# A switched-head feed-forward block: one query-key product per head instead of two projections per step, and gates for two tiles at once

### Which function is being tuned?

```python
def _L1_ffn_ref(x, q_w, k_w, v_w, o_w, sel_v_w, sel_o_w, route_scale):
    H, E, P, K = (8, 8, 128, 2)
    SCALE = 1.0 / np.sqrt(P)
    ...
    gate_v = _get_sel_gate(x, sel_v_w, rs)    # sigmoid, two best of 8 experts, divided by their sum, times rs
    gate_o = _get_sel_gate(x, sel_o_w, rs)
    q = jnp.einsum('bsd,hpd->bhsp', x, q_w.reshape(H, P, D))
    k = jnp.einsum('bsd,hpd->bhsp', x, k_w.reshape(H, P, D))
    xv = jnp.einsum('bsd,hedp->bshep', x, v_w.reshape(H, E, D, P))
    v = jnp.einsum('bshep,bshe->bhsp', xv, gate_v)
    att = jax.nn.softmax(jnp.einsum('bhqp,bhkp->bhqk', q, k) * SCALE, axis=-1)
    ctx = jnp.einsum('bhqk,bhkp->bqhp', att, v)
    weighted = ctx[:, :, :, None, :] * gate_o[..., None]
    out = jnp.einsum('bshep,hepd->bsd', weighted, o_w.reshape(H, E, P, D))
    return out
```

### Which lines change?

The layer norm gets a part behind it: TensorE turns the query and key weights of each head, VectorE copies them out, TensorE multiplies them head by head, and VectorE copies the product (8 x 128x128) over the room of the key weights. A step then makes one projection with the product in place of two, and the scores are made from it and a copy of the normed tokens (`xs`), which GpSimd makes once per tile. ScalarE copies 128 columns per step in place of 256. The gates are made for the two tiles of a body at once, in the body's first eight steps, on tiles twice as wide; only the last multiplication is done for each tile by itself (in steps 7 and 15).

```diff
+class HeadProducts:
+    Q_AT, K_AT, M_AT = (6, 7), (0, 1), (6, 7)
...
+    def tensor(self, pe, kept):
+        nc, st = self.nc, self.st
+        pe.wait_ge(self.w_in, 32)
+        for half in range(2):
+            for w, banks in ((self.qw, self.Q_AT), (self.kw, self.K_AT)):
+                for k in range(4):
+                    h = 4 * half + k
+                    mm = nc.tensor.transpose(st.psum[:, banks[half], PT * k:PT * (k + 1)],
+                                             w[:, FP * h:FP * (h + 1)], st.ident)
+            mm.then_inc(self.w_turned, 1)
+        for half in range(2):
+            pe.wait_ge(self.w_kept, 2 * half + 2)
+            for k in range(4):
+                h = 4 * half + k
+                mm = nc.tensor.matmul(st.psum[:, self.M_AT[half], D * k:D * (k + 1)],
+                                      self.turned_w[:, 0, PT * h:PT * (h + 1)],
+                                      self.turned_w[:, 1, PT * h:PT * (h + 1)], start=True, stop=True)
+            mm.then_inc(self.m_done, 1)
+
+    def vector(self, dve):
+        nc, st = self.nc, self.st
+        for half in range(2):
+            dve.wait_ge(self.w_turned, half + 1)
+            if half == 0:
+                nc.vector.tensor_copy(self.xs[:, 0], st.xnT_flat[:, 0:PT]).then_inc(self.xs_put, 1)
+            for a, banks in ((0, self.Q_AT), (1, self.K_AT)):
+                nc.vector.tensor_copy(self.turned_w[:, a, 512 * half:512 * (half + 1)], st.psum[:, banks[half], :]
+                                      ).then_inc(self.w_kept, 1)
+        for half in range(2):
+            dve.wait_ge(self.m_done, half + 1)
+            nc.vector.tensor_copy(self.product[:, 512 * half:512 * (half + 1)], st.psum[:, self.M_AT[half], :]
+                                  ).then_inc(self.m_kept, 1)
...
-        layer_norm(nc, st, "n5", stats_made=True, loads=load_weights, on_group=logits, on_scalar=probabilities)
+        layer_norm(nc, st, "n5", stats_made=True, loads=load_weights, on_group=logits, on_scalar=probabilities,
+                   behind=heads_of)
...
-        GATE_STEPS = 19
-        GATE_PARTS = {0: (0,), 2: (1,), 3: (2,), 5: (3,), 6: (4,), 7: (5,)}
+        prob_of, picked, choice, cand = (
+            st.qT[:, 2 * RH * FE * k:2 * RH * FE * (k + 1)].rearrange("p (a e) -> p a e", e=FE) for k in range(4))
+        GATE_STEPS = 20
+        GATE_PARTS = {0: (0,), 2: (1,), 3: (2,), 4: (3,), 5: (4,), 6: (5,), 7: (6,), 15: (7,)}
...  TensorE, the step
-                            xt = st.xnT_flat[:, bass.ds((2 * i + k // FH) * PT, PT)]
-                            nc.tensor.matmul(psum[:, QK_BANK, 0:PT], qw[:, FP * h:FP * (h + 1)], xt,
-                                             start=True, stop=True)
-                            nc.tensor.matmul(psum[:, QK_BANK, PT:2 * PT], kw[:, FP * h:FP * (h + 1)], xt,
+                            if h == 0:
+                                pe.wait_ge(heads_of.xs_put, 2 * i + k // FH + 1)
+                            nc.tensor.matmul(psum[:, QK_BANK, 0:PT], product[:, D * h:D * (h + 1)], xs[:, k // FH],
                                              start=True, stop=True).then_inc(qk_done, 1)
...
-                                                      qk[:, c, 0, L * b:L * (b + 1)], qk[:, c, 1, L * b:L * (b + 1)],
+                                                      qk[:, c, L * b:L * (b + 1)], xs[:, par, L * b:L * (b + 1)],
...  ScalarE, the step
-                                act.wait_ge(gate_step, GATE_STEPS * (t + 1))
+                                act.wait_ge(gate_step, GATE_STEPS * i + GATE_STEPS - 1 if k < 2 * FH and (k - VL) // FH == 0
+                                            else GATE_STEPS * (i - 1) + GATE_STEPS)
...
-                            nc.scalar.activation(qk[:, k % 2].rearrange("p a t -> p (a t)"),
-                                                 psum[:, QK_BANK, 0:2 * PT], ACT.Copy).then_inc(qk_kept, 1)
+                            nc.scalar.activation(qk[:, k % 2], psum[:, QK_BANK, 0:PT], ACT.Copy).then_inc(qk_kept, 1)
...  GpSimd, the step
+                        if k % FH == XL and is_live(i, k, XL - FH):
+                            t = 2 * i + k // FH + 1
+                            wait_count(pool, s_done, FH * (t - 1))
+                            nc.gpsimd.tensor_copy(xs[:, (k // FH + 1) % 2], xnT_room[:, bass.ds(t * PT, PT)]
+                                                  ).then_inc(heads_of.xs_put, 1)
...  VectorE, the step
-                            for part in GATE_PARTS.get(k % FH, ()):
-                                make_gates(2 * i + k // FH, k // FH, part)
+                            for part in GATE_PARTS.get(k, ()):
+                                make_gates(i, part)
```

More of the change, by code:

```diff
@@ L1681, in rope_self_attention, with __init__, gpsimd @@
         clear_counts(nc, sems)
+class HeadProducts:
+    Q_AT, K_AT, M_AT = (6, 7), (0, 1), (6, 7)
+    def __init__(self, nc, st, qw, kw, turned_w, product, w_in, xs, sem):
+        self.nc, self.st, self.qw, self.kw, self.turned_w, self.product = nc, st, qw, kw, turned_w, product
+        self.w_in, self.xs = w_in, xs
+        self.w_turned, self.w_kept, self.m_done, self.m_kept, self.xs_put = map(sem, (
+            "w_turned", "w_kept", "m_done", "m_kept", "xs_put"))
+    def gpsimd(self, pool, kept):
+        pass
+    def tensor(self, pe, kept):
[29 more added lines that the diff above has]
+                                  ).then_inc(self.m_kept, 1)
 def switch_head_ffn(nc, st):
@@ L1741, in probabilities @@
                 nc.scalar.activation(routing[:, 512 * k:512 * (k + 1)], psum[:, LOGIT_BANK + k, :], ACT.Sigmoid)
-        layer_norm(nc, st, "n5", stats_made=True, loads=load_weights, on_group=logits, on_scalar=probabilities)
+        scaled = sb("scaled", [PT, 2, FE, FP])
+        xs = sb("xs", [PT, 2, PT])
+        xnT_room = st.xnT_pad[:].rearrange("p b l -> p (b l)")
+        product = st.qT[:, FH * FP:2 * FH * FP]
+        heads_of = HeadProducts(nc, st, qw, kw, scaled[:].rearrange("p a e q -> p a (e q)"), product, w_in, xs, sem)
+        layer_norm(nc, st, "n5", stats_made=True, loads=load_weights, on_group=logits, on_scalar=probabilities,
+                   behind=heads_of)
         xs_hi = sb("xs_hi", [PT, 2, PT], F32R)
         xs_lo = sb("xs_lo", [PT, 2, PT], F32R)
-        qk = sb("qk", [PT, 2, 2, PT])
+        qk = sb("qk", [PT, 2, PT])
         pT = sb("pT", [PT, FH, L])
@@ L1753, in switch_head_ffn @@
         inv = sb("inv", [PT, FH])
-        scaled = sb("scaled", [PT, 2, FE, FP])
         half = st.spare_consts[:, 0:4 * FP].rearrange("p (k d) -> p k d", k=4)
@@ L1761, in switch_head_ffn @@
         pair = sb("pair", [PT, 2, D])
-        choice = sel[:].rearrange("p (a e) -> p a e", e=FE)
         RH = 2 * FH
[L1764 to L1770, removed]
-        GATE_STEPS = 19
-        GATE_PARTS = {0: (0,), 2: (1,), 3: (2,), 5: (3,), 6: (4,), 7: (5,)}
+        prob_of, picked, choice, cand = (
+            st.qT[:, 2 * RH * FE * k:2 * RH * FE * (k + 1)].rearrange("p (a e) -> p a e", e=FE) for k in range(4))
+        best = sb("best", [PT, 2, 2 * RH])
+        first = sb("first", [PT, 2 * RH])
+        weight = sb("weight", [PT, 2 * RH])
+        GATE_STEPS = 20
+        GATE_PARTS = {0: (0,), 2: (1,), 3: (2,), 4: (3,), 5: (4,), 6: (5,), 7: (6,), 15: (7,)}
         gate_step = sem("gate_step")
@@ L1836, in step @@
                             if isinstance(i, int) and i == 0 and k == 0:
-                                pe.wait_ge(w_in, 32)
-                            xt = st.xnT_flat[:, bass.ds((2 * i + k // FH) * PT, PT)]
-                            nc.tensor.matmul(psum[:, QK_BANK, 0:PT], qw[:, FP * h:FP * (h + 1)], xt,
-                                             start=True, stop=True)
-                            nc.tensor.matmul(psum[:, QK_BANK, PT:2 * PT], kw[:, FP * h:FP * (h + 1)], xt,
+                                pe.wait_ge(heads_of.m_kept, 2)
+                            if h == 0:
+                                pe.wait_ge(heads_of.xs_put, 2 * i + k // FH + 1)
+                            nc.tensor.matmul(psum[:, QK_BANK, 0:PT], product[:, D * h:D * (h + 1)], xs[:, k // FH],
                                              start=True, stop=True).then_inc(qk_done, 1)
@@ L1948, in _, with make_gates @@
                 over_k = lambda a: a.unsqueeze(2).broadcast_to([PT, FH, L])
[L1949 to L1955, removed]
+                over_e = lambda a: a.unsqueeze(2).broadcast_to([PT, a.shape[1], FE])
+                rank = cst["rank8"].unsqueeze(1).broadcast_to([PT, 2 * RH, FE])
+                def make_gates(pair, part):
+                    done = [GATE_STEPS * pair + (0, 4, 7, 10, 13, 16, 18, 19)[part]]
                     def stepped(instruction):
@@ L1964, in make_gates @@
                         stepped(nc.vector.tensor_copy(prob_of.rearrange("p a e -> p (a e)"),
-                                                      routing[:, bass.ds(t * 2 * HE, 2 * HE)]))
```

(11 more changed lines are left out.)

### What did one profiled run look like?

The page is one execution under the profiler, slowest core; times in us unless marked ns, Lnnn a source line. Parts: engine busy times, 40 slices in busy tenths (PEclk is TensorE's granted clock), DMA queues, the critical chain, the costliest instruction groups (busy, mean ns, idle before and its releaser), DMA issues. The chain is left out here.

```text
span 1666.6 us, 35965 instructions
## 1 busy us (share of the span) xinstructions
PE 1458.3 (88%) x10148; PEld 1070.5 (64%) x10148; DVE 1202.9 (72%) x2957; ACT 878.1 (53%) x2756; POOL 677.9 (41%) x885
## 2 busy tenths in 40 slices
PE   2899999877699978999999845658999999999998
PEld 1455555467599866777777412246777777777775
DVE  5598989887100036888888667857888889788888
ACT  1355555422133325666666322348777677667665
POOL 0255554400300042333333375306666556556564
PEclk8899999987899989999999865558999999999999
DMA  2121211021345321222222000033000000000000
GB/s 80 61 64 63 63 63 61 31 70 45 130 151 155 121 72 53 59 60 58 59 57 58 7 1 0 0 114 115 3 3 4 2 2 4 2 2 2 4 2 4
DMA packets 102379, 79.38 MB, mean 48 GB/s; under 512 B 9860, under 2 KB 98648, under 8 KB 102168
## 3 DMA queue, kind: packets, MB, share of 16 engines
q1 hardware_dynamic: 81142, 57.35, 12.1%
q10 hardware_dynamic: 19618, 18.00, 3.2%
q0 software_dynamic: 1536, 3.15, 0.7%
HBM read 48.71 MB, written 12.78 MB: 37 GB/s over the span
## 5 line engine op out<-in xcount | busy, mean ns | idle before, releaser
L1889 ACT ACTIVATE f_scaled<-psum,f_gate 128x128 f32<-128x128 f32 x1024 | 279.6, 389 | 63.1 <-DVE f_gate L2008 33.0
L2042 DVE SCALAR_TENSOR_TENSOR f_acc<-psum,f_gate,f_acc 128x128 f32<-128x128 f32 x960 | 259.5, 342 | 34.6 <-PE psum L1789 33.7
L1935 POOL TENSOR_TENSOR consts<-f_scaled 128x512 f32<-128x512 f32 x128 | 166.3, 1300 | 201.6 <-ACT f_scaled L1889 199.6
L1421 ACT ACTIVATE d_prob<-d_prob,d_ntop 128x257 f32<-128x257 f32 x256 | 128.1, 502 | 106.4 <-DVE d_ntop L1359 104.1
L1287 PE MATMUL psum<-ctx_all,d_qbd 128*128 (+1 forms) x512 | 127.9, 394 | 7.0 <-DMA d_mask_rows<-mask_dram 6.0
L555 PE MATMUL psum<-a_qbd,a_kT 128*128 128x512 f32 x256 | 124.6, 609 | 0.8 <-ACT a_kT L653 0.7
L1354 DVE TENSOR_TENSOR d_prob<-psum,d_mask_rows 128x514 f32<-128x514 f32 x128 | 88.2, 689 | 48.7 <-PE psum L1287 48.3
L1787 PE MATMUL psum<-f_w_hi,f_xs_lo 128*128 128x512 f32 x256 | 115.2, 450 | 4.5 <-ACT f_scaled L1889 3.9
L1787 PE MATMUL psum<-f_w_hi,f_cT_lo 128*128 128x512 f32 x256 | 115.2, 450 | 1.2 <-DVE f_acc L2042 0.8
L1287 PEld LDWEIGHTS psum<-ctx_all,d_qbd 128*128 128x128 f32 x512 | 93.9, 193 | 28.4 <-issue 9.3
L670 ACT ACTIVATE a_prob<-a_prob 128x1024 f32<-128x1024 f32 x64 | 67.6, 1057 | 77.5 <-DVE a_prob L621 77.4
(11 more groups left out here) (301 smaller groups left out, 3402.3 us busy)
## 6 DMA issues: line engine op xcount, KB each, us to landing
ctx_all<-a_ctxT ACTq DMA_DIRECT2D x64, 129.5 KB, 2.0
p_ctxT<-ctx_all SPq DMA_DIRECT2D x64, 129.5 KB, 2.0
d_mask_rows<-mask_dram SPq DMA_DIRECT2D x64, 128.5 KB
a_ctx_in<-in_ctx SPq DMA_DIRECT2D x64, 128.0 KB, 2.1
v_dram<-p_v ACTq DMA_DIRECT2D x64, 128.0 KB, 2.3
c_w<-in_L_ffn_W SPq DMA_DIRECT2D x32, 256.0 KB
d_v<-v_dram SPq DMA_DIRECT2D x64, 128.0 KB
wall<-in_L_ffn_v_w SPq DMA_DIRECT2D x4, 512.0 KB, 4.1
```

The lines of the kernel that those rows point to most:

```text
L1421: ins = nc.scalar.activation(prob[:, j % 2, g, :], prob[:, j % 2, g, :], ACT.Exp, bias=ntop[:, j % 2, g:g + 1], accum_out=total[:, j % 2, ...
L1889: a = nc.scalar.activation(scaled[:, (k - VL) % 2, e, :], psum[:, V_BANK + f, FP * (e % 4):FP * (e % 4 + 1)], ACT.Copy, scale=gate[:, (k - ...
L1935: nc.gpsimd.tensor_tensor(half, scaled[:, c, 0:4, :], scaled[:, c, 4:8, :], ALU.add).then_inc(v_half, 1)
L2042: ins = nc.vector.scalar_tensor_tensor(acc[:, e % 4], part, g, acc[:, e % 4], ALU.mult, ALU.add)
```

### How long did it take before?

| what | before |
|---|---|
| median of three runs | 1664.08 us |
| profiled execution, its span | 1666.6 us |
| block's steps | about 1105 us to the end |
| busy from 1200 to 1600 us: TensorE, VectorE, ScalarE, GpSimd | 383.47, 340.13, 286.48, 240.50 us |
| granted TensorE clock from 1200 to 1600 us | 0.99 |
| the same from 1100 to 1120 and 1120 to 1140 us | 0.64, 0.59 |
| DMA from 1120 to 1140 us, from 1200 to 1600 us | 146 GB/s, 3 GB/s |

### What happened to the run time?

Faster: a run takes 0.61% less time than it did.

The change takes the median from 1664.09 us (1663.52 to 1670.35, four runs) to 1655.34 us (1653.95 to 1661.20, four runs): 0.9939 of the time before in the comparison of the runs, with a 95% interval of 0.9918 to 0.9960 (the quotient of the two medians is 0.9947). The medians differ by 8.75 us. The forecast was 1640 us, 24 us less, with a range of 1626 to 1655 us.

The account below looks back on a forecast made before the run. TensorE was taken to pace the steps, VectorE to be the next limit. Odd-tile steps 12 us, their start stalls 14 and even tiles perhaps 4 make 30 us saved, against 5 lost at the start: 1640 us, 1626 to 1655.

Parts of the forecast that it names:

- One projection less saves 0.22 us in every step that TensorE paces: TensorE's steps without a tile end, 3.85 us each: 0.22 us less; 112 of 128 counted, 25 us where VectorE keeps up.
- The start is held back by 5 us by the chain of transposes, copies and products: Where the routing sigmoids run: the product's mostly serial work delays the block's end and the weight stream by 5 us.
- Wide gates save VectorE some 4 us of work per pair of tiles: VectorE's gates: about 2 us per pair from wider operations, about as much again from small operations made once.
- The odd tile gives back 3.8 us (1.8 for the projections, 2 of a stall of some 3 at its start): Odd tiles: 0.22 us per step, 12 us in all; start stall of some 3 us shrinks by 2, 14 us in seven pairs.
- The loop's end keeps its stall: End of the loop's body: the stall there stays, so no gain was counted.
- VectorE, made late by the bunched gates, holds the even tile's steps near 3.9 us, and even tiles still save some 4 us in all: Even tiles, where all gates now fall: VectorE holds steps near 3.9 us; perhaps 4 us still saved.
- an opposite side: Bunched gates delay whole even tiles, 3 us more per pair, odd tiles give little: about 1672 us; chance of slower 0.06.

### Why the forecast of 1640 us was too low

The main cause: the change makes the gates of two tiles at once, in groups of wide VectorE operations, and places the third group in the step in which VectorE also adds up the tile that ends. Two operations of that group run beside additions of GpSimd there and take 1.32 and 0.83 us in place of 0.42. So VectorE is late with the low half of the split context, which TensorE's next context product waits for. TensorE idles 2.35 us once per body of 16 steps, and in five of the loop's seven bodies the next step begins at a granted clock of about half and takes 5.1 to 5.3 us in place of 3.64. These two steps of a body together lose 3.9 us against the pace.

Two runs show it. With that gate group moved one step later, and the small group behind it by one too, the kernel took 1632.54 us, 0.9794 of the time before, where the change as it is has 0.9939: 1.4%, 24 us, hung on its place. With the group left where it is and GpSimd's additions cut to 4 of 128 columns the kernel took 1635.93 us, 0.9812 of the time before, and the two steps lost 1.3 us. So the crowded step without GpSimd's hold costs 1.3 of the 3.9 us; the other 2.6 us are GpSimd's hold on the two operations and the lower clock behind the longer wait.

- **One projection less saves 0.22 us in every step that TensorE paces: right.** A step went from 3.85 to 3.63 us. With the query-key product alone, and the gates made tile by tile as before, a body took 64.15 us where it had taken 66.38, 2.2 us less of the 3.5 that 16 x 0.22 would be: the steps at the tiles' starts in which TensorE waits for VectorE gave nothing back (4.71, 4.13, 4.41 and 4.63 us, before 4.67, 4.02, 4.45 and 4.63).
- **The start is held back by 5 us by the chain of transposes, copies and products: right, a little less.** The first context product came 4.1 us later.
- **Wide gates save VectorE some 4 us of work per pair of tiles: right.** Its busy time over six bodies went from 338.44 to 313.81 us, 4.1 us per body.
- **The odd tile gives back 3.8 us (1.8 for the projections, 2 of a stall of some 3 at its start): mechanism right, the stall mis-sized.** The odd tile went from 32.28 to 29.20 us, 3.1 less. The stall was only 1.36 us (4.45 and 4.63 us in two steps of 3.86); it is gone, and with the gates made tile by tile it was there again (4.41 and 4.63 us). Over seven bodies 22 us came in place of 26.
- **The loop's end keeps its stall: wrong, in the change's favour.** The two steps there took 6.09 and 4.67 us before and 4.63 and 3.86 after; with the product alone they took 5.81 and 4.71, so it is the gates that did it. The trace fits the reason that the last gate group is one operation there (0.31 us) in place of three (1.13 us from the first's start to the last's end), but no run tested it alone. Part of the gain is the clock: before, the second of the two steps took 5.4 us, at a granted clock of about half, in three of the six bodies and 3.9 in the others, and after the change 3.9 in all.
- **VectorE, made late by the bunched gates, holds the even tile's steps near 3.9 us, and even tiles still save some 4 us in all: this step failed.** The even tile went from 34.10 to 35.67 us, 1.6 more per body, 11 us over seven in place of 4 less. The forecast had spread VectorE's load evenly over the tile. In the trace the loss stands in few steps. With the tile's steps counted 0 to 7, steps 3 and 7 took 3.70 and 3.64 us, but step 5, in which TensorE waits until the tile's sum and the gate group are done, took 6.21 and step 6 behind it 4.95. The even load was wrong the other way too: with that group one step later the even tile took 31.96 us, 2.1 less per body than before, and steps 3 to 7 took 3.66 to 3.96 us. The price was worked out from an operation's time when alone as well: two of the group's operations took 1.32 and 0.83 us in place of 0.42.

The forecast had also named an opposite side, bunched gates that keep VectorE late through whole even tiles, at about 1672 us. It came true in part: not through the whole tile, but above all in one step of it. That sum does not come out of its own terms: 3 us in each of seven pairs and 5 us at the start make 26 us, so 1690 us if the odd tiles give back little. The sum of the profiled execution: 4.1 us lost at the start, 1.7 gained up to 1224 us, 9.1 gained in six bodies of 1.5 each, 0.7 gained after them, together 7.4 us by these rounded terms and 7.3 between the spans.

GpSimd, which the profile names after the change with 15% of the chain of waits and 14.0 us of TensorE's idle time, was not late with the values that TensorE waits for. With its additions cut to 4 of 128 columns TensorE still waited 1.03 us at that place, for VectorE, and with the gate group moved GpSimd was gone from the chain, though it did the same work. Its part was of another kind: its additions held up the two gate operations, and that made 1.32 of the 2.35 us.

One stall stays open: step 2 of the even tile takes 4.72 us in every kernel with the wide gates, 1.1 over the pace of 3.64, and neither the moved group nor the shortened additions changed it.

### What carries over to other kernels?

When work is regrouped, count it per step and not per tile: an engine that is busy 85% on the average, as VectorE was before (340 of 400 us), still stops its consumers in the one step where two batches meet. Look first at what already stands in the step to which something is moved, and at what another engine does beside it there. Order the operation that the next engine waits for ahead of the batch that nobody waits for yet. And where a wait has several conditions, check when each was met: the engine that the profile names may only have been the last to finish something else.

### What did the runs show of the hardware?

- A VectorE operation with both operands in SBUF waits for a GpSimd addition that has begun, and a GpSimd addition waits for such an operation in turn. A gate operation on 128x256 elements started at 1251.17 us, 0.23 us after a GpSimd addition, and ended 0.28 us after that addition's end (1252.49 and 1252.21): 1.32 us, where it takes 0.42 alone. With GpSimd's additions shortened to 0.2 us it took 0.42 us, and one of those additions, begun 0.08 us after it, took 0.41 us and ended 0.07 us behind it. A VectorE reduction, with one operand in SBUF, kept its time: the one over the softmax's exponentials took 411 ns both in the seven cases of the change's trace from 1200 to 1600 us that began inside a GpSimd addition and in the six that did not. The Trainium skill, page "SBUF — State Buffer", sections "Who interferes with whom" and "Summary: rules for kernel authors", says that a VectorE instruction with two inputs in SBUF contends with a GpSimd instruction that reads SBUF, and that the second of them to issue is blocked until the first is done. The trace agrees, with 1.32 us against 0.42 for the one order and 0.41 against 0.2 for the other.
- TensorE's granted clock was 1.00 from 1236 to 1251 us, then the engine idled 2.35 us, and from 1253.70 to 1257.30 us it was 0.53, near the lower of its two levels (1.2 of 2.4 GHz); from 1257.50 it was 1.00 again. After an idle time of 1.03 us, with GpSimd's additions shortened, it stayed at 1.00 (1244.20 to 1247.50 us). The two stretches in the view by windows, the change first (busy us of TensorE, its weight loads, VectorE, ScalarE and GpSimd, then the clock, the DMA's share and GB/s):

```profile
1253.70:1257.30 3.60, 3.60 (x18) 2.80 (x18) 2.70 (x12) 1.87 (x7) 0.00 (x0) 0.53 0.00 0
...
1244.20:1247.50 3.30, 3.30 (x23) 2.70 (x24) 2.70 (x13) 2.40 (x10) 0.00 (x0) 1.00 0.00 0
```

The longer wait cost a further 1.3 us on the average in the step behind it, over half of what it cost itself. It did so in five of the loop's seven bodies; in the other two the same wait was followed by a step of 3.7 us.
